# Attention of a ViT layer: the post-norm and the normalising of the mixes rescheduled, one PSUM bank for both halves' mixes, three for the scores

**Profile.** How to read it: one execution, slowest core, us unless ns; L and a number is a source line. 1 busy time by engine, 2 the same in 40 slices (tenths; PEclk the granted TensorE clock), 3 DMA queues, 4 the chain that set the end, 5 groups by cost and what they waited for, 6 DMA issues and landing times.

```text
span 3646.1 us, 79186 instructions
## 1 busy us (share of the span) xinstructions
PE 3044.6 (84%) x28105; PEld 2059.7 (56%) x28168; DVE 2887.6 (79%) x7872; ACT 1452.8 (40%) x2690; POOL 1336.3 (37%) x868
## 2 busy tenths in 40 slices
PE   6888888888888888888568888888888888888888
PEld 4334343433434343332467777777777777777777
DVE  4676766567665757664399999999999999999998
ACT  0554545455454545545123332333323333233332
POOL 0675756667576656757111111111111111111110
PEclk8999999999999999998689999999999999999999
DMA  2111101111110111100100000000000000000000
GB/s 57 37 37 36 38 20 39 37 26 35 34 37 19 38 36 36 37 21 20 57 3 2 2 2 3 2 2 2 3 2 2 2 2 3 2 2 2 2 3 4
DMA packets 60357, 67.84 MB, mean 19 GB/s; under 512 B 23089, under 2 KB 33230, under 8 KB 59998
## 3 DMA queue, kind: packets, MB, share of 16 engines
q1 hardware_dynamic: 60190, 65.56, 7.2%
HBM read 10.45 MB, written 4.19 MB: 4 GB/s over the span
## 4 chain that ended last, share of the span: by engine, by line
DVE 35%; issue 12%; PE 3%; DVEq 1%; DMA 0%; ACT 0%; SPq 0%; ACTq 0%
DVE ranks L1208 6%; DVE row_hot L1302 4%; DVE sided L1295 4%; DVE vals L1310 4%; DVE tops L1203 4%; DVE place L1221 2%; DVE block_hot L1283 2%; PE weight_ps L1020 2%; DVE match L1226 1%; DVE best L1216 1%; DVE coded L1237 1%; DVE expert L1258 1%; DVE cand L1211 1%; DVE choice L1250 0%; PE up_ps L1032 0%
## 5 line engine op out<-in xcount | busy, mean ns | idle before, releaser
L585 ACT ACTIVATE probs<-score 128x512 f32<-128x512 f32 (+3 forms) x1536 | 741.0, 491 | 795.4 <-PE score L437 558.6
L693 DVE TENSOR_REDUCE maxima<-wide 128x1 f32<-128x640 f32 (+5 forms) x704 | 686.0, 1025 | 176.2 <-PE wide L410 175.3
L624 POOL TENSOR_TENSOR sums<-sums,probs 128x2048 f32<-128x2048 f32 (+3 forms) x256 | 780.5, 3049 | 104.7 <-ACT probs L585 85.1
L1020 PE MATMUL weight_ps<-sided,row_hot 128*128 128x64 f16 x8192 | 353.9, 203 | 283.5 <-DVE row_hot L1302 148.9
L1134 POOL CAST ranksf<-ranks 128x128 f32<-128x128 uint32 x64 | 23.8, 372 | 1507.8 <-DVE ranks L1208 1507.8
L1090 ACT ACTIVATE vals<-inner_ps 128x512 f32<-128x512 f32 x512 | 306.1, 598 | 663.7 <-PE inner_ps L1007 663.7
L434 PE MATMUL score<-stack 98*128 98x512 f16 (+3 forms) x1536 | 508.8, 340 | 36.0 <-ACT probs L585 17.2
L1020 PEld LDWEIGHTS weight_ps<-sided,row_hot 128*128 128x128 f16 x8192 | 308.6, 104 | 365.5 <-DVE vals L1310 156.1
L408 PE MATMUL wide<-stack 96*128 96x512 f16 (+3 forms) x1536 | 405.7, 341 | 111.0 <-DVE maxima L693 86.3
L1007 PE MATMUL inner_ps<-xT,down 128*128 128x128 f32 x4096 | 479.5, 278 | 2.2 <-ACT vals L1090 2.2
L1007 PEld LDWEIGHTS inner_ps<-xT,down 128*128 128x128 f32 x4096 | 474.1, 191 | 2.8 <-ACT vals L1090 2.4
(11 more groups left out here) (119 smaller groups left out, 3778.5 us busy)
## 6 DMA issues: line engine op xcount, KB each, us to landing
stack<-parts SPq DMA_DIRECT2D x768, 64.0 KB, 2.0
out_dram<-result SPq DMA_DIRECT2D x64, 64.0 KB, 1.5
down<-in_downT_dram SPq DMA_DIRECT2D x1, 2048.0 KB, 10.7
stack<-neg_parts SPq DMA_DIRECT2D x64, 8.0 KB, 1.8
x_next<-in_xT_dram SPq DMA_DIRECT2D x8, 116.0 KB
x_here<-in_xT_dram SPq DMA_DIRECT2D x8, 116.0 KB
peT<-in_peT_dram SPq DMA_DIRECT2D x1, 512.0 KB, 4.4
peb<-in_pe_dram SPq DMA_DIRECT2D x1, 512.0 KB, 5.5
```

The costliest lines, as they stand in the source:

```text
L585: nc.scalar.activation(probs[u % RING][:, h, 0:w], score[h % 2][:, 0:w], ACT.Exp)\
L624: nc.gpsimd.tensor_tensor(dst, dst, src, ALU.add).then_inc(pool_sums, 1)
L693: nc.vector.tensor_reduce(maxima[:, heads[0]:heads[0] + n, qt], src, AX_X, ALU.max)\
L1020: mm = nc.tensor.matmul(weight_ps[:, k % 2, 2 * BLOCKS * s:2 * BLOCKS * (s + 1)], row_hot[:, t // NEAR, :, t % NEAR], sided[:, FAR * part ...
```

**Old kernel.**

- time, median of 3 (lowest, highest): 3657.86 us (3649.91, 3663.01)
- profiled execution: its time, its span: 3647.88 us, 3646.1 us
- attention's part of the span: the first 19 of the 40 slices and part of the twentieth
- busy over the whole span: TensorE, VectorE, ScalarE, GpSimd: 84%, 79%, 40%, 37%
- granted TensorE clock, mean of the span: 0.939 of full

**Computes.**

```python
h = x.reshape(8, 1024, 29) @ W + pe                      # embedding
xh = einsum('bsi,hoi->bhso', h, Wl) + bl
Q, K, V = (einsum('bhsi,hid->bhsd', xh, w) for w in (Wq, Wk, Wv))
A = softmax(where(causal, -inf, einsum('bhsd,bhtd->bhst', Q, K)))
F = einsum('bhst,bhtd->bhsd', A, V)
h = layernorm(h + cat(F) @ Wo.T + bo)                    # (y - mean) / sqrt(var + eps)
h = layernorm(h + ffn(h))                                # not touched
```

**Patch.**

- The two halves' mixes share one PSUM bank. ScalarE copies it out to `catT` (at (4, 3), and at (0, 3) of the next group), and VectorE multiplies `catT` by the reciprocal of the totals in place. The bank that is left becomes a third one for scores.
- The total of the first half moves from (11, 3) to (0, 0) of the next group, so both halves are normalised there.
- Of the norm, VectorE's pass that centres `y` and its pass that scales into `h1` give way to eight ScalarE activations with scale and bias, one to a tile. Statistics, deviation and inversion move to group 1; VectorE reads the output map's result in two halves, each from one bank of a wide buffer; the embedding goes in two halves as well.
- The pieces of the second pair of heads come in reverse, the small ones last; the turning of the maxima goes from (10, 0) to (10, 2); in group 0 the pieces begin at (2, 3) instead of (4, 2).

The diff, without the declarations of semaphores, the embedding's halves, the bookkeeping of buffer uses and the tail after the last group:

```diff
 PAIRS = 2
-PIECES = [piece for p in range(PAIRS)
-          for piece in [(qt, (2 * p, 2 * p + 1)) for qt in (2, 3)] + [(qt, (0, 1, 2, 3)) for qt in (0, 1) if p]
-          + [(qt, (h,)) for qt in range(4, QT) for h in (2 * p, 2 * p + 1)]]
+PIECES = ([(qt, (0, 1)) for qt in (2, 3)] + [(qt, (h,)) for qt in range(4, QT) for h in (0, 1)]
+          + [(qt, (h,)) for qt in range(QT - 1, 3, -1) for h in (2, 3)] + [(qt, (2, 3)) for qt in (3, 2)]
+          + [(qt, (0, 1, 2, 3)) for qt in (1, 0)])
 FIRST_OF_PAIR = (0, 10)
 
 
+SCORES = 3
 MIX_SLOT = 1
+TOTAL_AT = ((0, 0), (1, 2))
 VALUES_AT = ((0, 2), (0, 3))
 VALUES_COPIED = (1, 0)
-TOTAL1_AT = (1, 2)
 OUT_GROUP = 0
-OUT_AT = ((1, 3), (2, 0), (2, 2), (2, 3), (3, 0), (3, 2), (3, 3), (4, 0))
-DEVIATE_AT = (6, 3)
-SCALE_AT = (7, 0)
+OUT_AT = ((1, 0), (1, 2), (1, 3), (2, 0), (3, 0), (3, 2), (3, 3), (4, 0))
+OUT_HALF = QT // 2
+EVICTED_AT = ((4, 3), (0, 3))
+NORM_GROUP = 1
+STATS_AT = (1, 0)
+DEVIATE_AT = (3, 3)
+INVERT_AT = (4, 0)
+NORMED_FROM = 4
 EMBED_GROUP = GROUPS - 2
 EMBED_AT = ((1, 3), (2, 0))
-ROWS_AT = (10, 0)
+ROWS_AT = (10, 2)
 Q_AT = ((10, 2), (10, 3))
 Q_ROUNDED = (11, 0)
 K_AT = ((11, 0), (11, 2))
 K_ROUNDED = (11, 3)
-TOTAL0_AT = (11, 3)
 PIECE_SLOTS = [(2, 3)] + [(u, h) for u in range(3, 10) for h in (0, 2, 3)]
-PIECE_SLOTS_OUT = [(4, 2), (4, 3)] + [(u, h) for u in range(5, 10) for h in range(HG)]
+PIECE_SLOTS_OUT = ([(2, 3), (3, 1), (4, 2), (4, 3)] + [(u, h) for u in range(5, 9) for h in range(HG)]
+                   + [(9, 0), (9, 2)])
 
 
...
-    score = [ctx.enter_context(nc.psum_tensor(f"score{i}", [P, CHUNK], F32)) for i in range(2)]
-    mixed = [ctx.enter_context(nc.psum_tensor(f"mixed{c}", [P, CHUNK], F32)) for c in range(2)]
+    score = [ctx.enter_context(nc.psum_tensor(f"score{i}", [P, CHUNK], F32)) for i in range(SCORES)]
+    mixed = ctx.enter_context(nc.psum_tensor("mixed", [P, CHUNK], F32))
...
-            e = score[h % 2]
+            e = score[(HG * u + h) % SCORES]
             if u == 0 and h == 0:
                 pe.wait_ge(rows_stacked, ROWS_INC * (n + 1))
-            pe.wait_ge(exponentials, 48 * n + HG * u + h + 1)
+            if not (is_first(b) and g == 0 and HG * u + h < SCORES):
+                pe.wait_ge(exponentials, 2 + 48 * n + HG * u + h + 1 - SCORES)
...
-                pe.wait_ge(mixed_free[c], n + 1)
+                pe.wait_ge(mixed_free, 2 * n + c + 1)
...
-                mm = nc.tensor.matmul(mixed[c][rows, off:off + w], values[g % 2][:, kt, rows],
+                mm = nc.tensor.matmul(mixed[rows, off:off + w], values[g % 2][:, kt, rows],
...
-            buf, k = loop_use(b, g, "out", last)
             image = image_of(b, g)
-            if 0 in tiles:
-                wait_empty(pe, buf, k)
-                pe.wait_ge(x_here_loaded, 16 * (image + 1))
             for t in tiles:
-                if P * t % CHUNK == 0:
-                    pe.wait_ge(mixed_free[P * t // CHUNK], 1 + GROUPS * (image + 1))
-                cols = slice(P * t, P * (t + 1))
+                half, at = t // OUT_HALF, t % OUT_HALF
+                buf, k = loop_use(b, g, f"out{half}", last)
+                if at == 0:
+                    wait_empty(pe, buf, k)
+                    pe.wait_ge(x_here_loaded, 16 * (image + 1))
+                    pe.wait_ge(normalised, 2 * GROUPS * (image + 1) - 1 + half)
+                cols, dst = slice(P * t, P * (t + 1)), wide[buf][:, P * at:P * (at + 1)]
                 for gm in range(GROUPS):
-                    nc.tensor.matmul(wide[buf][:, cols], catT[:, gm, cols], woT[:, gm, :], start=(gm == 0), stop=False)
-                mm = nc.tensor.matmul(wide[buf][:, cols], x_here[:, cols], wtok[:], start=False, stop=True)
-            if QT - 1 in tiles:
-                mm.then_inc(wide_full[buf], 1)
-
-        embed(None, 0, range(2), False)
+                    nc.tensor.matmul(dst, catT[:, gm, cols], woT[:, gm, :], start=(gm == 0), stop=False)
+                mm = nc.tensor.matmul(dst, x_here[:, cols], wtok[:], start=False, stop=True)
+                if at == OUT_HALF - 1:
+                    mm.then_inc(wide_full[buf], 1)
...
+        def evict_mix(b, g, c, last):
+
+            act.wait_ge(mixes, RING + 12 * (GROUPS * b + g) + (4, 12)[c])
+            if c == 0 and g == OUT_GROUP and not is_first(b):
+                buf, k = loop_use(b, -1, "out1", last)
+                act.wait_ge(wide_full[buf], k + 1)
+            nc.scalar.copy(catT[:, g % GROUPS, CHUNK * c:CHUNK * (c + 1)], mixed[:]).then_inc(mixed_free, 1)
+
+        def deviate(image):
+            act.wait_ge(moments_ready, 2 * QT * (image + 1))
             nc.scalar.activation(rstd[:], moments[:, :, 1], ACT.Sqrt, bias=eps[:, 0:1]).then_inc(deviation, 1)
+
+        def norm_tile(image, t):
+            if t == 0:
+                act.wait_ge(nrm_ready, image + 1)
+            dst = h1[:, QT * image + t, :] if isinstance(image, int) else \
+                h1[:, bass.ds(image * QT + t, 1), :].rearrange("p o d -> p (o d)")
+            nc.scalar.activation(dst, y[:, t, :], ACT.Identity, bias=shift[:, t:t + 1], scale=rstd[:, t:t + 1])\
+              .then_inc(normed, 1)
...
+                        if (u, h) == EVICTED_AT[0]:
+                            evict_mix(b, g, 0, last)
+                        if (u, h) == EVICTED_AT[1] and not (is_first(b) and g == 0):
+                            evict_mix(b, g - 1, 1, last)
+                        if (u, h) == DEVIATE_AT and g == NORM_GROUP and not is_first(b):
+                            deviate(b - 1)
+                        if h == HG - 1 and u >= NORMED_FROM and g == NORM_GROUP and not is_first(b):
+                            norm_tile(b - 1, u - NORMED_FROM)
...
-                pool.wait_ge(mixed_free[c], n + 1)
+                if not (is_first(b) and g == 0):
+                    pool.wait_ge(normalised, 2 * n + c - 1)
...
         def normalise(b, g, c, last):
             n = GROUPS * b + g
             buf, k = loop_use(b, g, f"total{c}", last)
+            if not (isinstance(n, int) and n == 0 and c == 0):
+                dve.wait_ge(normalised, 2 * n + c)
             dve.wait_ge(wide_full[buf], k + 1)
-            dve.wait_ge(mixed_free[1 - c], n + 1 + c)
             nc.vector.reciprocal(recip[:], wide[buf][:, 0:CHUNK]).then_inc(wide_free[buf], 1)
             wait_read(dve, buf, k)
-            nc.vector.tensor_tensor(catT[:, g % GROUPS, CHUNK * c:CHUNK * (c + 1)], mixed[c][:], recip[:], ALU.mult)\
-              .then_inc(mixed_free[c], 1)
-
-        def centre(b, g, last):
-
-            buf, k = loop_use(b, g, "out", last)
+            dve.wait_ge(mixed_free, 2 * n + c + 2)
+            here = catT[:, g % GROUPS, CHUNK * c:CHUNK * (c + 1)]
+            nc.vector.tensor_tensor(here, here, recip[:], ALU.mult).then_inc(normalised, 1)
+
+        def read_output(b, g, half, last):
+
+            buf, k = loop_use(b, g, f"out{half}", last)
             image = image_of(b, g)
+            if not (isinstance(image, int) and image == 0):
+                dve.wait_ge(normed, QT * image)
             dve.wait_ge(wide_full[buf], k + 1)
-            nc.vector.tensor_tensor(y[:].rearrange("p t d -> p (t d)"), wide[buf][:],
-                                    peb[:].rearrange("p t d -> p (t d)"), ALU.add).then_inc(wide_free[buf], 1)
-            wait_read(dve, buf, k)
+            tiles = slice(OUT_HALF * half, OUT_HALF * (half + 1))
+            nc.vector.tensor_tensor(y[:, tiles, :].rearrange("p t d -> p (t d)"), wide[buf][:, 0:CHUNK],
+                                    peb[:, tiles, :].rearrange("p t d -> p (t d)"), ALU.add).then_inc(outputs_read, 1)
+            dve.wait_ge(outputs_read, 2 * image + half + 1)
+            dve.sem_inc(wide_free[buf], 1)
+
+        def moments_of(image):
             for t in range(QT):
                 nc.vector.bn_stats(stats[:, t, :], y[:, t, :]).then_inc(moments_ready, 1)
             dve.wait_ge(moments_ready, 2 * QT * image + QT)
             dve.sem_inc(passed, 1)
             for t in range(QT):
                 nc.vector.bn_aggr(moments[:, t, :], stats[:, t, :]).then_inc(moments_ready, 1)
-            dve.wait_ge(moments_ready, 2 * QT * (image + 1))
-            nc.vector.tensor_tensor(y[:], y[:], moments[:, :, 0:1].broadcast_to([P, QT, D]), ALU.subtract)\
-              .then_inc(centred, 1)
-
-        def scale(b, g):
-            image = image_of(b, g)
+
+        def invert(image):
             dve.wait_ge(deviation, image + 1)
             nc.vector.reciprocal(rstd[:], rstd[:]).then_inc(rstd_ready, 1)
-            dve.wait_ge(centred, image + 1)
             dve.wait_ge(rstd_ready, image + 1)
-            dst = h1[:, QT * image:QT * (image + 1), :] if isinstance(image, int) else h1[:, bass.ds(image * QT, QT), :]
-            nc.vector.tensor_tensor(dst, y[:], rstd[:, :, None].broadcast_to([P, QT, D]), ALU.mult).then_inc(normed, 1)
-            dve.wait_ge(normed, image + 1)
-
-        add_positions(None, 0, False)
```

(145 more changed lines are left out.)

**Predicted.** Attention was taken as bound by TensorE's in-order stream, with only its waits removable: 3657.9 - 45 (norm) - 5 (clock) - 35 (turning) - 5 (third bank) + 12 (totals) = 3580 us, range 3540 to 3628.

**After the run.** The kernel now needs 1.3% more time.

The changed kernel takes 3701.18 us (median of 4 runs, 3698.27 to 3708.64) against 3654.24 us before (4 runs, 3649.91 to 3663.01). The ratio is 1.0128 with a 95% interval of 1.0103 to 1.0154: slower by 1.3%, where 3580 us was predicted.

What follows compares the result with a forecast made beforehand.

Steps and rivals of the forecast that it cites:

- Only TensorE's waits in the attention can change: Attention: TensorE's work stays the same, so only its waits, nearly all for VectorE, can go; start from 3657.9 us.
- The strongest way to a slower end: Attention's 64 half changes: TensorE waits 1.5 us each for ScalarE's copy, costing 96 us, ending near 3710 us; slower: 0.05.
- The attention as a whole: All attention terms together: savings of 45, 5, 35 and 5 us less 12 us back, from 3657.9 to 3580 us.
- The norm on ScalarE: Seven norms inside the attention loop: both passes leave VectorE, removing TensorE stops of 6.4 us each, 45 us.
- The clock: Attention stretch with the norm: granted clock 0.91 against 1.00 before it; without the long stops, another 5 us saved.
- The pieces' order and the later turning: Turning of the maxima, 31 groups: smaller last pieces and two more places of scores save 35 of 49 us.
- The third bank for scores: Attention scores: it can only take the 9.0 us of TensorE's waits for exponentials; 5 us saved.
- The mixes' wait: Mixes' single bank: waiting for ScalarE's copy would be similar to the 27.8 us for the normalising; nothing counted.
- 12 us back for the totals: Each group's start: both totals in the tail and VectorE's extra reciprocal crowd the first pieces, costing 12 us.

**Why the prediction was wrong.**

The main cause of the slowdown lies outside the attention. The change made VectorE's attention code 29 instructions longer, and VectorE's loop of the feed-forward, 280 instructions of unchanged code, came to lie where a part of it is loaded anew at each jump back: the queue that loads VectorE's instructions moved 1.70 MB in place of 0.46 MB. Each of its 29 jumps back then stopped VectorE twice, some 2.5 us before the first MAX8 (the instruction that starts an iteration) and 1.4 us behind the fourth: 117.0 us, and some 15 us of waits that hang on them, on the engine that is busy 95% of that stage. Three runs show it. With 24 useless VectorE instructions ahead of that loop the changed kernel took 3571.1 us in place of 3701.2 us and the gaps were gone. The kernel before, with 20 of them and no other edit, took 3739.3 us in place of 3652.0 us and had the gaps. With 8 of them it took 3656.0 us, in one run, and had none.

The Trainium skill, "Runtime: NRT & Kernel Launch", section "Instruction fetch mechanics", describes such a thing: most engines hold two blocks of 256 instructions, refilled in sequence, and a taken branch to a block outside of the two has to be loaded before the engine goes on. The traces agree: by that page a loop of 280 instructions lies in two blocks or in three depending on where it starts, and the second gap marks a border (it moved from behind 4 MAX8 to behind 13 as the loop was put 9 instructions nearer). As an estimate by the page's 256 instructions and that border, the loop of the kernel before ended 13 instructions short of the next border; the runs with 8 and with 20 more lie on either side of it.

Point by point, what was predicted and what was measured:

- **Only TensorE's waits in the attention can change, so the sum is taken from 3658 us downward.** This is the step that failed. It put the feed-forward, half of the span, at nothing, without a reason beyond that the diff does not touch it; it changed by +130 us. Without that the kernel takes 3571.1 us, inside the range that was stated. The strongest way to a slower end that was named, TensorE standing for ScalarE's copy of the single bank of mixes for 96 us, did not occur; the profile after shows 1.1 us of waits for that copy.
- **The attention as a whole, 78 us less.** It was right in size: everything ahead of the first MAX8 took 81.6 us less, and with the feed-forward's loop lying well again the kernel took 3571.1 us against 3652.0 us of before, 81 us less. But that it came out right is luck: the terms of that sum were wrong, and their errors cancelled (59 and 28 us where 35 and 5 were counted, and nothing where 50 less 12 were).
- **The norm on ScalarE, 45 us, and 5 us by the clock.** Measured: nothing, for the norm together with the single bank, the normalising in place and the moved total. With the old order of pieces and two banks for scores put back, so that these four made up most of what was left of the change, the kernel took 3653.3 us against 3649.3 us before. The price of the old stops was read rightly: between 200 and 1650 us the 14 long ones cost 44.8 us. But in their place came seven others of 2.2 to 2.4 us, 16.4 us, each behind a VectorE multiply in place that took about 3 us where it had taken 0.69 us; and waits for the reciprocals (25.4 us in that stretch, 5.8 us of it there before), for the scores (12.0 us of waits for exponentials against 8.1 us) and for the projections' low parts (7.6 us against 1.3 us). What the norm would be worth without the normalising in place was not tried.
- **The clock.** That the change raises it was wrong too: it was 0.93 over that stretch against 0.96, and the same number of matmuls took 25 us longer. Summed over windows of 1 us, TensorE was at the lower level for some 194 us against 112 us. Nearly every fall, in both kernels, stands at a stop of 1.3 us or more, the new ones for reciprocals among them. So the stops that came cost clock as the ones that went had; how much each weighs was not isolated.
- **The pieces' order and the later turning, 35 us.** The matmul that turns a group's finished row maxima was to stop waiting for the last of VectorE's reductions, with small ones last and two more places of scores ahead of it. The mechanism was right and the size too small: putting both back cost 59 us, of which the turning's wait of 1.4 us a group is, as an estimate over 31 groups, some 44 us.
- **The third bank for scores, 5 us.** It was read off the 9.0 us that TensorE waited for exponentials, and measured 28 us: the term was mis-sized. TensorE's waits account for 5 us of the 28 in sum; some 19 us, by an estimate from the matmuls' busy time, are matmuls that took 144.3 ns in place of 142.2 ns. The cause of that stays open.
- **The mixes' wait, nothing gained.** Too low: the rows show 27.8 us before (for `catT`) and 5.7 + 1.1 us after. In the profile after, ScalarE's copy frees the bank sooner than VectorE's reciprocal and multiply did.
- **12 us back for the totals.** Too small: TensorE's waits for the reciprocals alone rose from 6.2 to 28.7 us between 200 and 1700 us, and the stops behind the slow multiplies come on top.

**What to carry to other kernels.**

A loop of unchanged code can be fast or slow by where it starts (here one of 280 VectorE instructions), and any edit ahead of it that makes the same engine's stream longer or shorter moves it; here that was worth 130 us, more than the whole change. When an untouched stage changes its time, look for "issue" gaps at the first instructions behind a loop's jump and for more bytes on an instruction queue, and shift the loop by a few idle instructions before judging the edit. And weigh a move of work from a busy engine by undoing the parts, one at a time where that can be built: here the group of edits that removed the clearest stops of the trace brought new ones and was worth nothing in sum, and the two that looked small carried all of the gain.

**What the hardware showed that was not expected.**

- The cost of a jump back depends on what stands behind it. With the border 4 MAX8 into the loop the second gap was 1.40 us, with 13 it was 0.49 us; the first was 2.47 and 2.50 us.
- VectorE's multiply in place in SBUF (`catT` by `recip`, 128x512) took 691 ns at the least and 3023 ns at the most, where the same multiply with one operand in PSUM had taken 691 to 693 ns in all 64 cases. The long ones end half a microsecond behind a GpSimd sum. The timeline of the changed kernel with 24 idle VectorE instructions ahead of the feed-forward's loop, at one group's start:

```profile
739.32 3.33 DVE L751 RECIPROCAL recip<-wide 128x512 f32<-128x512 f32 x1
...
740.75 3.42 POOL L657 TENSOR_TENSOR sums<-probs 128x1536 f32<-128x1536 f32 x1
...
742.70 0.39 PE L415 MATMUL wide<-stack 96*128 96x512 f16 x1 [1.77 <-DVE recip L751]
742.77 1.96 DVE L755 TENSOR_TENSOR catT<-catT,recip 128x512 f32<-128x512 f32 x1
```

The GpSimd sum ends at 744.17 us and the multiply at 744.73 us. In the profile after, 60 of these multiplies took 87.8 us between 200 and 1700 us, a mean of 1464 ns, where the 57 of the same window before took 39.4 us: 48 us more on VectorE, which is why its load did not fall although two passes left it. The Trainium skill, "SBUF — State Buffer", section "SBUF: two separate sides", says that a VectorE operation with two SBUF inputs and a GpSimd operation that reads SBUF share a port pair, and that whichever starts first has it for its whole instruction. This trace agrees: the GpSimd sum started first, and the multiply ended only behind it. It was not tried what the kernel gains without it.
